# The split of q and k into three bfloat16 parts: the remainder goes from GpSimd to VectorE, the middle part from VectorE to ScalarE

## The chip, the core and the metric

The kernel runs on one core of a Trainium2 chip. The metric is the device time in microseconds (us). A core has TensorE for matrix products (PE, with its weight loads as PEld), VectorE (DVE), ScalarE (ACT), GpSimd (POOL) and queues that issue DMAs (SP's is the one used most). The engines run side by side and meet only at semaphores; each takes its own instructions in the order in which they were written.

## The reference, cut to what matters

One decoder layer over 8 sequences of 256 tokens with 256 features: a retention layer, cross-attention with 16 heads of 16 features, and a mixture of 16 experts. The part that the change touches is the cross-attention's q and k:

```
q = query @ wq + bq                      # 16 heads of 16 features
k = key @ wk + bk
scores = einsum('bqhd,bkhd->bhqk', q, k) # causal mask, softmax(scores / 16), times v
```

The kernel computes the scores from bfloat16 numbers without losing the accuracy of float32: q and k, each with its bias, are written as a sum of three bfloat16 parts, high, middle and low. high is the value rounded to bfloat16, the remainder is value minus high, middle is the remainder rounded, and low is the remainder minus middle. Six products of parts (`COMBOS`) are stacked along the contraction.

The other part that the change touches is the last normalisation before the experts: `x = x + ffn(layernorm(x))`, with rows gathered by expert.

## The kernel before, in words

The eight sequences are taken in four pairs of 512 tokens. First the retention layer runs for the four pairs (`retention`). After the third pair's retention, the projections of pair 0 for the cross-attention are made (`project(0, i)`, ten pieces: 0 to 3 transpose the normalised rows and the context, 4 and 5 are q's two groups of 8 heads, 6 and 7 are k's, 8 and 9 are v). Then one long loop over steps T does the attention. Twelve steps (`BANKS`) are one sequence. In a step TensorE writes one bank of scores (`scores`), and, 15 steps behind, one bank of transposed shifted scores (`shifted`); VectorE takes the maxima of the first (`maxima`), ScalarE the exponential of the second (`exps`), GpSimd zeroes what is above the diagonal (`select`), and TensorE multiplies with the values every third step (`weigh`). After the last step of a sequence its maxima are turned by TensorE (line 1164), negated and split by VectorE (`maxima_rows`, line 825 and 826) and sent by SP's queue into a row of q's stack (`max_rows`).

The order of each engine's queue is written out by hand. The pieces of the next pair are put at the steps `PIECES` = 0, 2, 4, 6, 8, 10, 13, 15, 18, 20 of the pair's 24, so that pieces 4 to 7 stand at 8, 10, 13 and 15; the rest of the split stands at `SPLITS` = 10, 13, 15, 17 and SP's copies at `STACKS` = 13, 14, 15, 17. Pair 1 is thus prepared at T = 0 to 20 (needed from T = 24), pair 2 at T = 24 to 44, and pair 3 at T = 48 to 68. For pairs 1 to 3 all pieces share bank 7, with the turned maxima too; pair 0 alternates between banks 2 and 3. TensorE writes a piece only once the piece before it in that bank has been read (`pieces_read`, or the wait in `project`).

For each of the four groups n of a pair the split goes like this before the change. ScalarE reads the piece from PSUM twice, with the bias: into `qk` in float32 (line 595) and into `parts` 0 in bfloat16 (line 597). GpSimd subtracts the second from the first in place (`rest`, line 460). VectorE rounds that to `parts` 1 (line 790) and subtracts for `parts` 2 (line 791). `qk` has one slot for each of the two groups, so n + 2 waits for n's line 791. SP issues three DMAs for the high part (line 327) and three for the two others (line 332), 24 for a pair.

After the attention of a sequence its epilogue is spread over later steps as visits: VectorE's statistics (visit 2), GpSimd's (variance + eps)^-0.5 (`norm3`, put 9 steps in), VectorE's choice of expert (visit 4, put 12 steps in) and its place (visit 5), GpSimd's scatter to the slots. For sequences 6 and 7 (`LATE` is 6) `norm3` also writes the normalised rows for TensorE itself (`late_rows`, line 481). `norm3` of sequence 6 stands in GpSimd's queue ahead of the last three `select`s (T = 108, 109 and 110), on which TensorE's last `weigh` waits. Then `last_closing` finishes sequence 7, and the experts follow (lines 1386 and 1410).

Of the kernel before, what the change touches and what calls it, by code (L numbers as in the profile page):

```python
# [61 lines left out]
def decoder_layer(nc, x, ctx_in, wq1, wk1, wv1, theta, wq, bq, wk, bk, wv, bv, wo, bo,  # L62
# [6 lines left out]
    with ExitStack() as stack:  # L69
# [173 lines left out]
        pj_pe, pj_act, pj_dve, split_ok = sem("pj_pe"), sem("pj_act"), sem("pj_dve"), sem("split_ok")  # L243
        rest_ok = sem("rest_ok")

# [141 lines left out]
        def _(pool):  # L387
# [68 lines left out]

            def rest(p, n):
                which, g = n // 2, n % 2
                pool.wait_ge(pj_act, 8 * p + 5 + n)
                pool.tensor_tensor(qk[:, g, :], qk[:, g, :], parts[:, which, g, 0, :], ALU.subtract  # L460
                                   ).then_inc(rest_ok, 1)

            def select(b, u, j):
# [8 lines left out]
            def norm3(b):  # L472
                pool.wait_ge(x3_ok, b + 1)
                link(pool.tensor_scalar(var3[:], rec[:, b % 2, :, D + 1:D + 2], EPS, None, ALU.add))
                pool.tensor_tensor(rec[:, b % 2, :, D + 1:D + 2], var3[:],
                                   mhalf[:, 0:2].rearrange("p (q a) -> p q a", a=1), ALU.pow).then_inc(rstd3, 1)
                if b >= LATE:
                    pool.wait_ge(rstd3, b + 1)
                    pool.wait_ge(pj_pe, 10 * (PAIRS - 2 + b % 2) + 2)
                    for q in range(2):  # L480
                        pool.tensor_scalar(late_rows(b)[:, q, :], rec[:, b % 2, q, 0:D], rec[:, b % 2, q, D:D + 1],
                                           rec[:, b % 2, q, D + 1:D + 2], ALU.subtract, ALU.mult).then_inc(late_ok, 1)
# [14 lines left out]
            for p in range(PAIRS):  # L497
                retention(p)
                if p == FIRST_PROJECTED:
                    for n in range(2 * G):  # L500
                        rest(0, n)
            norm2(PAIRS - 1)
            for T in STEPS:
# [4 lines left out]
                for b, v in visits_at(T, POOL_VISITS, POOL_LAST):  # L508
                    if v == NORM:
                        norm3(b)  # L510
                    if v == 5:
                        scatter(b)
                if split_at(T):
                    rest(*split_at(T))
                if rows_at(T - 1):
# [21 lines left out]
        def _(act):  # L537
# [39 lines left out]
            def project(p, i):  # L577
# [7 lines left out]
                else:  # L585
                    which, g = (i - 4) // 2, i % 2
                    n = (2 * p + which) * G + g
                    if n >= G:
                        act.wait_ge(split_ok, n - G + 1)
                    if p >= 1:  # L590
                        act.wait_ge(stack_in[p - 1], STACKED)

                    if p == 0 and i == 4:
                        act.wait_ge(sm_in, 16 * 2 * G)
                    link(act.activation(qk[:, g, :], piece_bank(p, i), ACT.Identity,
                                        bias=cols[:, 1 + which, g:g + 1]))
                    act.activation(parts[:, which, g, 0, :], piece_bank(p, i), ACT.Identity,  # L597
                                   bias=cols[:, 1 + which, g:g + 1]).then_inc(pj_act, 1)

            def exps(b, u, j):  # L600
# [33 lines left out]
            for p in range(PAIRS):  # L634
                retention(p)
                if p == FIRST_PROJECTED:
                    for i in range(10):
                        project(0, i)
            for T in STEPS:
                if sums_at(T - 1) is not None:  # L640
# [4 lines left out]
                if piece_at(T):  # L645
                    project(*piece_at(T))
                for b, v in visits_at(T, ACT_VISITS):
                    if b < B - 1:
                        visit(b, v)
# [27 lines left out]
        def _(dve):  # L677
# [76 lines left out]
            def retention(p):  # L754
# [28 lines left out]
                if 1 <= p <= 2:  # L783
                    for i in range(TPP):
                        apply2(p - 1, i)

            def split(p, n):
                which, g = n // 2, n % 2
                dve.wait_ge(rest_ok, 2 * G * p + n + 1)
                link(dve.tensor_copy(parts[:, which, g, 1, :], qk[:, g, :]))  # L790
                dve.tensor_tensor(parts[:, which, g, 2, :], qk[:, g, :], parts[:, which, g, 1, :], ALU.subtract
# [46 lines left out]
            def visit(b, v):  # L838
# [24 lines left out]
                if v == 4:  # L863
# [12 lines left out]
                    for q in range(2):  # L876
# [10 lines left out]
                    dve.tensor_copy(rec[:, r, :, D + 3:REC].bitcast(U32),  # L887
                                    cst[:, C_TOK + 2 * b:C_TOK + 2 * b + 2].rearrange("p (q a) -> p q a", a=1))
                if v == 5:

# [43 lines left out]
            for p in range(PAIRS):  # L934
                retention(p)
                if p == FIRST_PROJECTED:
                    for i in range(10):
                        if 5 <= i <= 8:
                            split(0, i - 5)
# [4 lines left out]
            for T in STEPS:  # L944
# [12 lines left out]
                if piece_at(T):  # L957
                    project(*piece_at(T))
                if split_at(T):
                    split(*split_at(T))  # L960
# [34 lines left out]
        def _(pe):  # L995
# [96 lines left out]
            def pieces_read(p, i):  # L1092

                p, i = (p, i) if i else (p - 1, 10)
                if i <= 8:
                    pe.wait_ge(pj_act, 8 * p + i)
                else:
                    pe.wait_ge(pj_dve, 4 * p + 2 * (i - 8))

            def project(p, i):  # L1100
# [4 lines left out]
                elif i >= 2:  # L1105
                    pe.wait_ge(pj_act, i - 1)
                if i in (4, 6):
                    pe.wait_ge(pj_act, 8 * p + i - 2)
# [330 lines left out]
POOL_VISITS = {NORM: 9, 5: 17}  # L1439
POOL_LAST = {NORM: 9, 5: 15}  # L1440
LATE = B - 2
SP_VISITS = {3: 11}

PIECES = (0, 2, 4, 6, 8, 10, 13, 15, 18, 20)
SPLITS = (10, 13, 15, 17)
STACKS = (13, 14, 15, 17)
# [96 lines left out]
```

## Time and profile before

| | |
|---|---|
| median of 3 runs | 442.98 us (440.71 to 443.03) |
| the profiled execution | 437.14 us, its span 435.2 us |
| PE busy | 396.5 us, 91% of the span |
| DVE, POOL, ACT busy | 227.7 us, 167.0 us, 153.1 us |
| mean granted TensorE clock | 0.989 of full speed |

The span goes from the first to the last instruction; the profiled execution's time is 1.9 us longer. TensorE is busy most of the time, so the places that count are those where it stood idle and those where it waits for a chain of other engines. Retention and pair 0's projection take the first 77 us, the steps run to about 258 us, the closing of the last sequence to 272 us, and the experts the remaining 163 us.

### The profile page before, as it was taken

The page shows a single profiled execution, that of the slowest core. Times are in us where ns is not written, and L with a number is a line of the kernel's source. Part 1 is how long each engine was busy: PE and PEld are TensorE (multiplying, and loading weights), DVE is VectorE, ACT ScalarE, POOL GpSimd, SP SyncE. Part 2 cuts the span into 40 slices and gives each one's busy share as a digit, 9 for nine tenths or more (in the row PEclk, how much of TensorE's full clock was granted, in tenths as well). Part 3 has the DMA queues.
Part 4 walks back from the last instruction along what each step waited for, and adds up shares of the span by engine and source line. Part 5 has one row for each costly group of instructions (what it writes and reads, how often), then busy time and mean ns, then how long its engine had stood idle before and what let it go on. Part 6 is the DMA issues. An engine that isn't in the chain of part 4 may idle for free.

```text
span 435.2 us, 8373 instructions
## 1 busy us (share of the span) xinstructions
PE 396.5 (91%) x3246; PEld 334.7 (77%) x3246; DVE 227.7 (52%) x624; ACT 153.1 (35%) x315; POOL 167.0 (38%) x250
## 2 busy tenths in 40 slices
PE   8899989887999899979898769999999999999990
PEld 8798658545766677657666548999999999999990
DVE  4689665888568877697786346121322222223110
ACT  3222431344657367636565632212121122122110
POOL 4547561154328556554544645111112211111221
PEclk9999999999999999999999989999999999999996
DMA  7950173737114700281001026699987877881000
GB/s 240 339 143 0 61 193 86 243 84 194 23 44 138 204 28 25 80 230 59 27 26 40 34 56 225 185 383 380 325 275 247 277 236 235 268 266 34 11 20 8
DMA packets 53303, 64.97 MB, mean 149 GB/s; under 512 B 5244, under 2 KB 48173, under 8 KB 53264
## 3 DMA queue, kind: packets, MB, share of 16 engines
q1 hardware_dynamic: 50096, 60.09, 43.7%
q0 software_dynamic: 2304, 3.85, 2.8%
q10 hardware_dynamic: 864, 0.50, 0.4%
q8 instruction: 26, 0.43, 0.4%
q14 instruction: 13, 0.11, 0.1%
HBM read 43.04 MB, written 9.51 MB: 121 GB/s over the span
## 4 chain that ended last, share of the span: by engine, by line
PE 75%; DVE 11%; issue 3%; POOL 3%; SPq 3%; ACT 3%; DMA 1%; DVEq 0%; POOLq 0%; ACTq 0%
PE bank L1410 16%; PE bank L1386 16%; PE bank L1121 5%; PE bank L1207 4%; PE bank L1260 3%; PE bank L1041 2%; PE bank L1051 2%; PE bank L1152 2%; PE bank L1000 2%; PE bank L1398 2%; PE bank L1140 2%; PE bank L1186 2%; PE bank L1117 2%; DVE mx L817 2%; SPq L332 1%
## 5 line engine op out<-in xcount | busy, mean ns | idle before, releaser
L527 POOL DMA_INDIRECT out_dram<-region_q x32 | 29.2, 914 | 125.7 <-DVE region_q L976 120.9
L469 POOL TENSOR_SCALAR_AFFINE_SELECT pT<-pT 128x256 f32<-128x256 f32 (+1 forms) x96 | 47.6, 506 | 47.4 <-ACT pT L605 46.2
L605 ACT ACTIVATE pT<-bank 128x512 f32<-128x512 f32 x96 | 55.9, 595 | 22.6 <-PE bank L1186 11.9
L985 DVE TENSOR_SCALAR region_q<-bank 128x480 f32<-128x480 f32 x16 | 10.5, 657 | 81.9 <-PE bank L1386 81.9
L546 ACT ACTIVATE region_q<-bank 128x320 f32<-128x320 f32 (+1 forms) x40 | 18.7, 470 | 93.8 <-PE bank L1410 59.7
L817 DVE TENSOR_REDUCE mx<-bank 128x2 f32<-128x512 f32 x64 | 42.3, 682 | 2.9 <-PE bank L1152 2.7
L1410 PE MATMUL bank<-region_q,region_k 128*128 128x160 f32 x256 | 36.4, 300 | 0.0
L1386 PE MATMUL bank<-region_q,region_k 128*128 128x160 f32 x256 | 36.1, 299 | 0.0
L668 ACT ACTIVATE region_q<-bank 128x480 f32<-128x480 f32 (+1 forms) x32 | 16.1, 504 | 54.7 <-PE bank L1386 54.7
L1386 PEld LDWEIGHTS bank<-region_q,region_k 128*128 128x128 f32 x256 | 35.2, 190 | 0.0
L1410 PEld LDWEIGHTS bank<-region_q,region_k 128*128 128x128 f32 x256 | 35.0, 190 | 0.0
L1207 PE MATMUL bank<-pT,region_v 128*32 128x128 f32 (+1 forms) x512 | 27.9, 336 | 3.8 <-POOL pT L469 3.8
L546 ACT ACTIVATE oT<-bank 128x256 f32<-128x256 f32 (+1 forms) x41 | 17.1, 417 | 35.7 <-PE bank L1207 31.9
L813 DVE TENSOR_REDUCE mx<-bank 128x4 f32<-128x512 f32 x32 | 21.8, 681 | 8.4 <-PE bank L1143 8.1
L1207 PEld LDWEIGHTS bank<-pT,region_v 128*32 128x32 f32 x512 | 13.5, 109 | 15.0 <-POOL pT L469 5.0
L1186 PE MATMUL bank<-region_q,region_k 98*128 98x256 bf16 x128 | 24.1, 272 | 0.9 <-ACT pT L605 0.9
L1152 PE MATMUL bank<-region_k,region_q 96*128 96x256 bf16 x128 | 24.4, 272 | 0.0
L976 DVE SCALAR_TENSOR_TENSOR region_q<-bank,region_q 80x256 f32<-80x256 f32 x32 | 14.0, 476 | 17.1 <-PE bank L1398 17.1
L834 DVE TENSOR_SCALAR region_q<-region_q 80x256 f32<-80x256 f32 x32 | 11.9, 412 | 20.9 <-DMA region_q<-slots 17.8
L460 POOL TENSOR_TENSOR qk<-qk,parts 128x512 f32<-128x512 f32 x16 | 20.0, 1251 | 6.3 <-ACT parts L597 6.2
L492 POOL DMA_INDIRECT slots<-rec,slot_u x16 | 16.9, 1057 | 10.1 <-DVE slot_u L910 6.1
L1127 PE MATMUL bank<-wv_s,cT 128*128 128x256 f32 x64 | 15.8, 390 | 4.6 <-DVE region_v L802 4.2
(189 smaller groups left out, 853.5 us busy)
## 6 DMA issues: line engine op xcount, KB each, us to landing
region_k<-in_L_ffn_w_dram SPq DMA_DIRECT2D x16, 1024.0 KB, 6.2
region_w<-in_L_ffn_w_dram SPq DMA_DIRECT2D x8, 1024.0 KB, 5.9
region_v<-in_L_ffn_w_dram SPq DMA_DIRECT2D x8, 1024.0 KB, 5.7
region_q<-parts SPq DMA_DIRECT2D x48, 128.0 KB, 2.4
region_k<-parts SPq DMA_DIRECT2D x48, 128.0 KB, 2.4
slots<-blank SPq DMA_DIRECT2D x1, 2600.0 KB, 14.5
region_q<-slots SPq DMA_DIRECT2D x16, 162.5 KB, 5.1
cx<-in_ctx_dram SPq DMA_DIRECT2D x4, 512.0 KB, 4.6
```

The lines of the kernel that those rows point to most:

```text
L469: pool.affine_select(out=view, in_=view, compare_op=ALU.is_ge, fill=0.0, base=0, pattern=[[0, heads], [1, P]], channel_multiplier=-1).then ...
L527: pool.indirect_dma_start(out=out_rows, out_offset=bass.IndirectOffsetOnAxis(ap=xd[:, e % XR, j, D + 3:REC].bitcast(U32), axis=0), in_=yo[ ...
L546: return act.activation(dst, src, ACT.Copy)
L605: act.activation(pT[:, n % 6, :], bank[2 + n % 2], ACT.Exp, scale=1.0 / D ** 0.5).then_inc(exp_ok, 1)
L813: dve.tensor_reduce(mx[:, b % 2, 0, U * u:U * u + U], SCORE_BANK[n % 3].rearrange("p (h k) -> p h k", h=U), AX, ALU.max).then_inc(s_max, 1)
L817: dve.tensor_reduce(mx[:, b % 2, 1, h:h + 2], SCORE_BANK[n % 3].rearrange("p (h k) -> p h k", h=2), AX, ALU.max).then_inc(s_max, 1)
L1121: last = pe.matmul(piece_bank(p, i), (wq_p, wk_p)[which][:, k, g].rearrange("p d h -> p (d h)"), (xT, cT)[which][:, k, :], start=(k == 0), ...
L1152: last = pe.matmul(dst[:, i * S:(i + 1) * S], qst[0:KS, p % 2, h, o + P:o + S], kst[0:KS, p % 2, h, o:o + S], start=False, stop=(i == 1), ...
L1186: last = pe.matmul(dst[:, i * S:(i + 1) * S], kst[:, p % 2, h, o:o + P], qst[:, p % 2, h, o:o + S], start=True, stop=True)
L1207: last = pe.matmul(dst, lhs, rhs, start=(kt_ == 0), stop=(kt_ == 1), skip_group_check=True)
L1386: last = pe.matmul(bank[1 + f // 3][:, (f % 3) * CAP:(f % 3 + 1) * CAP], w1_s[e % WR][:, k, f * P:(f + 1) * P], xdT[:, k, :], start=(k == ...
L1410: last = pe.matmul(bank[4][:, k * CAP:(k + 1) * CAP], w2_s[e % WR][:, f, k * P:(k + 1) * P], hT[:, f, :], start=(f == 0), stop=(f == FT - ...
```

## The change: what it does

- ScalarE no longer writes `qk`. It writes only the high part. It has a new step `middle`, which rounds the remainder to `parts` 1, at the steps `MIDDLES` = 9, 11, 14, 16.
- VectorE has a new step `rest`: one scalar_tensor_tensor per group, (PSUM + bias) - high, into `qk`. It stands in the same step as the piece, after ScalarE's high part, on which it waits.
- VectorE's `split` keeps only the last subtraction, waits for `middle`, and stands at 10, 12, 15, 17.
- GpSimd's `rest` is gone.
- TensorE waits for `rest` too before it overwrites the bank of a q or k piece.
- The normalised rows of sequence 6 are written by VectorE in its visit 4 instead of by GpSimd in `norm3`; sequence 7's stay with GpSimd. `norm3` of sequences 6 and 7 is put 12 steps in instead of 9, behind the last `select` of sequence 7.

```diff
-                if b >= LATE:
+                if b == B - 1:
                     pool.wait_ge(rstd3, b + 1)
...
-                    n = (2 * p + which) * G + g
-                    if n >= G:
-                        act.wait_ge(split_ok, n - G + 1)
...
-                    link(act.activation(qk[:, g, :], piece_bank(p, i), ACT.Identity,
-                                        bias=cols[:, 1 + which, g:g + 1]))
                     act.activation(parts[:, which, g, 0, :], piece_bank(p, i), ACT.Identity,
                                    bias=cols[:, 1 + which, g:g + 1]).then_inc(pj_act, 1)
+
+            def middle(p, n):
+                which, g = n // 2, n % 2
+                act.wait_ge(rest_ok, 2 * G * p + n + 1)
+                copy(parts[:, which, g, 1, :], qk[:, g, :]).then_inc(mid_ok, 1)
...
+            def rest(p, n):
+                which, g = n // 2, n % 2
+                dve.wait_ge(pj_act, 8 * p + 5 + n)
+                if 2 * G * p + n >= G:
+                    dve.wait_ge(split_ok, 2 * G * p + n - G + 1)
+                dve.scalar_tensor_tensor(out=qk[:, g, :], in0=piece_bank(p, 4 + n), scalar=cols[:, 1 + which, g:g + 1],
+                                         in1=parts[:, which, g, 0, :], op0=ALU.add, op1=ALU.subtract
+                                         ).then_inc(rest_ok, 1)
+
             def split(p, n):
                 which, g = n // 2, n % 2
-                dve.wait_ge(rest_ok, 2 * G * p + n + 1)
-                link(dve.tensor_copy(parts[:, which, g, 1, :], qk[:, g, :]))
+                dve.wait_ge(mid_ok, 2 * G * p + n + 1)
                 dve.tensor_tensor(parts[:, which, g, 2, :], qk[:, g, :], parts[:, which, g, 1, :], ALU.subtract
                                   ).then_inc(split_ok, 1)
...
+                    if b == LATE:
+                        dve.wait_ge(pj_pe, 10 * (PAIRS - 2 + b % 2) + 2)
+                        for q in range(2):
+                            dve.tensor_scalar(late_rows(b)[:, q, :], rec[:, r, q, 0:D], rec[:, r, q, D:D + 1],
+                                              rec[:, r, q, D + 1:D + 2], ALU.subtract, ALU.mult).then_inc(late_ok, 1)
...
                 if i <= 8:
                     pe.wait_ge(pj_act, 8 * p + i)
+                    if i >= 5:
+                        pe.wait_ge(rest_ok, 2 * G * p + i - 4)
...
-POOL_LAST = {NORM: 9, 5: 15}
+POOL_LAST = {NORM: 12, 5: 15}
...
-SPLITS = (10, 13, 15, 17)
+MIDDLES = (9, 11, 14, 16)
+SPLITS = (10, 12, 15, 17)
```

## Rows read from the trace of the kernel before

**Rows 1.** Waits of the whole span: who for whom, total us, times, longest.

```profile
PE bank L1207 <- POOL pT L469: 3.8, 2, 3.4
PE bank L1127 <- DVE region_v L802: 4.2, 3, 1.4
```

**Rows 2.** Groups by form: shapes and count | busy us, mean ns | idle before.

```profile
L460 POOL TENSOR_TENSOR qk<-qk,parts 128x512 f32<-128x512 f32 x16 | 20.0, 1251 | 6.3 <-ACT parts L597 6.2
...
L791 DVE TENSOR_TENSOR parts<-qk,parts 128x512 bf16<-128x512 f32 x16 | 12.9, 803 | 0.6
...
L595 ACT ACTIVATE qk<-bank,cols 128x512 f32<-128x512 f32 x16 | 11.0, 687 | 21.8 <-PE bank L1121 20.2 <-DVE parts L791 1.6
L597 ACT ACTIVATE parts<-bank,cols 128x512 bf16<-128x512 f32 x16 | 11.0, 687 | 0.5
...
L790 DVE CAST parts<-qk 128x512 bf16<-128x512 f32 x16 | 9.4, 589 | 13.1 <-POOL qk L460 13.1
```

**Rows 3.** The same view: the forms nearest to the operations that are added.

```profile
L976 DVE SCALAR_TENSOR_TENSOR region_q<-bank,region_q 80x256 f32<-80x256 f32 x32 | 14.0, 476 | 17.1 <-PE bank L1398 17.1
...
L719 DVE TENSOR_SCALAR xn<-xs,mv,rstd 128x256 f32<-128x256 f32 x16 | 8.5, 562 | 0.0
...
L736 DVE TENSOR_TENSOR xs<-xs,bank 128x256 f32<-128x256 f32 x16 | 5.9, 414 | 2.5 <-PE bank L1087 2.5
...
L763 DVE TENSOR_TENSOR xT_low<-bank,xT_high 128x512 fp32r<-128x512 f32 x8 | 5.1, 683 | 0.9 <-ACT xT_high L546 0.9
...
L481 POOL TENSOR_SCALAR xn<-rec 128x256 f32<-128x256 f32 x4 | 4.9, 1224 | 0.2
...
L546 ACT ACTIVATE wv_high<-region_w 128x512 fp32r<-128x512 f32 x1 | 0.6, 647 | 0.0
```

**Rows 4.** Timeline, end of pair 0's projection: start, length, idle before in brackets.

```profile
58.58 1.99 PE L1127 MATMUL bank<-wv_s,cT 128*128 128x256 f32 x8 [0.21 <-ACT parts L597]
...
61.34 1.41 DVE L802 TENSOR_TENSOR region_v<-bank,bv_s 128x256 f32<-128x256 f32 x4
...
62.86 1.10 PE L1085 MATMUL bank<-region_q 128*128 128x256 f32 x4 [1.41 <-issue]
```

**Rows 5.** Timeline, pair 1, from steps 10 and 11 to step 24.

```profile
88.92 0.69 ACT L597 ACTIVATE parts<-bank,cols 128x512 bf16<-128x512 f32 x1
...
89.75 0.38 PE L1164 MATMUL bank<-cst,mx 128*16 128x128 f32 x2 [1.26 <-ACT parts L597]
...
92.31 1.88 SPq L327 DMA_DIRECT2D region_q<-parts  x3
...
106.41 1.90 SPq L332 DMA_DIRECT2D region_k<-parts  x3
...
110.32 0.38 PE L1140 MATMUL bank<-mask_b,ident_b 128*128 128x512 bf16 x1 [0.68 <-DMA region_k<-parts]
```

**Rows 6.** Timeline of ACT, PE and DVE, pairs 2 and 3 (steps 34, 35, 63).

```profile
126.96 0.69 ACT L597 ACTIVATE parts<-bank,cols 128x512 bf16<-128x512 f32 x1
...
128.31 0.38 PE L1164 MATMUL bank<-cst,mx 128*16 128x128 f32 x2
...
185.43 1.41 DVE L790 CAST parts<-qk 128x512 bf16<-128x512 f32 x1
```

**Rows 7.** Timeline, the last steps.

```profile
252.81 0.59 ACT L605 ACTIVATE pT<-bank 128x512 f32<-128x512 f32 x1
...
253.86 2.45 POOL L481 TENSOR_SCALAR xn<-rec 128x256 f32<-128x256 f32 x2
...
256.27 1.35 POOL L469 TENSOR_SCALAR_AFFINE_SELECT pT<-pT 128x512 f32<-128x512 f32 x3
...
257.68 1.27 PE L1207 MATMUL bank<-pT,region_v 128*32 128x256 f32 x16 [3.40 <-POOL pT L469]
...
259.22 0.19 DVE L897 TENSOR_TENSOR ahead<-bank,hot 128x32 f32<-128x32 f32 x1 [3.18 <-PE bank L1287]
```

**Rows 8.** Windows: busy us of each engine, granted clock, DMA share, GB/s.

```profile
258.00:260.00 2.00, 2.00 (x28) 1.34 (x21) 0.68 (x4) 0.38 (x1) 0.00 (x0) 0.50 0.00 1
```

More of the change, by code:

```diff
@@ L243, in decoder_layer @@
         pj_pe, pj_act, pj_dve, split_ok = sem("pj_pe"), sem("pj_act"), sem("pj_dve"), sem("split_ok")
-        rest_ok = sem("rest_ok")
+        rest_ok, mid_ok = sem("rest_ok"), sem("mid_ok")
         s_pe, s_max, m_pe, m_ok = sem("s_pe"), sem("s_max"), sem("m_pe"), sem("m_ok")
@@ L455, in retention @@
                     bias_residual(p - 1)
[L457 to L461, printed above, removed]
             def select(b, u, j):
@@ L498, in _ @@
                 retention(p)
-                if p == FIRST_PROJECTED:
-                    for n in range(2 * G):
-                        rest(0, n)
             norm2(PAIRS - 1)
@@ L512, in _ @@
                         scatter(b)
-                if split_at(T):
-                    rest(*split_at(T))
                 if rows_at(T - 1):
@@ L638, in _ @@
                         project(0, i)
+                        if 5 <= i <= 8:
+                            middle(0, i - 5)
             for T in STEPS:
@@ L646, in _ @@
                     project(*piece_at(T))
+                if split_at(T, MIDDLES):
+                    middle(*split_at(T, MIDDLES))
                 for b, v in visits_at(T, ACT_VISITS):
@@ L937, in _ @@
                     for i in range(10):
+                        if 4 <= i <= 7:
+                            rest(0, i - 4)
                         if 5 <= i <= 8:
@@ L958, in _ @@
                     project(*piece_at(T))
+                if piece_at(T) and 4 <= piece_at(T)[1] <= 7:
+                    rest(piece_at(T)[0], piece_at(T)[1] - 4)
                 if split_at(T):
@@ L1106, in project @@
                     pe.wait_ge(pj_act, i - 1)
+                    if i >= 6:
+                        pe.wait_ge(rest_ok, i - 5)
                 if i in (4, 6):
```

## The prediction

> **What bounds the kernel now.** First the busy shares: TensorE at 91% of the span, VectorE 52%, GpSimd 38%, ScalarE 35%. So an edit on another engine counts only where TensorE waits for it, and the second view is that of the waits, filtered to TensorE and read by stretch. The long ones are few: 3.8 us for GpSimd's `select` before the last `weigh`, 3.4 of it in one piece, and three waits of up to 1.4 us for VectorE's v tiles, one in each of the pairs 1 to 3 [rows 1]. Third, the timeline around these and around each split. Two more places show there: a gap of 1.41 us at the end of pair 0's projection [rows 4], and 0.68 us at step 24, where TensorE waits for the last of SP's copies into the stack [rows 5].
>
> **The change, part by part.** All sums are made on the profiled execution (437.14 us, span 435.2), and carried to the median of 442.98 by the difference.
>
> Prices. Removed for each of 16 groups: one ScalarE read of PSUM, 0.69 us; GpSimd's subtraction, 1.25; VectorE's rounding, 0.59 on the mean [rows 2]. Added: ScalarE's middle part. The nearest row reads 128x512 from SBUF and took 0.65 [rows 3], a neutral swap for the 0.69. VectorE's scalar_tensor_tensor with PSUM and SBUF inputs, 128x512, is not in the trace. Below it stands the tensor_tensor of that size from PSUM, 0.683; above it twice the scalar_tensor_tensor of 256 columns, 0.952; the latter form took 0.476 where a tensor_tensor of 256 took 0.414 [rows 3], so I take 0.683 + 0.06 = 0.74. VectorE's own work grows by 0.15 us a group, 2.4 in all, against the mean of the rounding. Sequence 6's rows cost VectorE 2 x 0.41 = 0.8 (the 0.562 mean of that form is stretched; 2 x 0.562 = 1.1 is the upper end) instead of GpSimd 2.45 [rows 3, 7].
>
> In these rows the rounding has a mean of 0.589 but lasted 1.41 once, beside GpSimd's subtraction [rows 2, 6]. The Trainium skill (SBUF — State Buffer, "Who interferes with whom") says that a VectorE copy in a 2-port mode, or one with two SBUF inputs against a GpSimd read, and a GpSimd operation lock each other out for a whole instruction, and that an instruction with one SBUF input outside these modes does not. The stretched rounding agrees. By that rule the new remainder, with one input in PSUM, is never stretched; by the mean of the old rows it could be. The sum below doesn't need it.
>
> *Pair 0.* Before, TensorE's piece 9 starts at 58.58, when ScalarE has read piece 7 twice after a wait for the `qk` slot; v's last tiles are read at 61.34 to 62.75, after the last split, and TensorE, which has turned its rows meanwhile, starts the retention's last product at 62.86 after 1.41 idle [rows 4]. After: piece 6 waits for high (0.69) and remainder (0.74) in turn instead of two ScalarE reads (2 x 0.69), so it starts within 0.1 of before. ScalarE reads each piece once, and the 1.25 of GpSimd leaves the ring of `qk`, so pieces 7 and 8 follow back to back, and piece 9 starts when piece 8 ends, 0.6 earlier, at 57.95. VectorE is through its four splits by about 58.9 (before 61.4), reads v's first two tiles at once and the last two when piece 9 ends at 59.95, 2 x 0.35 later: 60.7. The retention product starts at about 60.85: -2.0. Bounds: -0.6 if VectorE is as late as before relative to piece 9, -2.4 if the remainder is cheaper. What is late next: SP's copies of pair 0, which end by about 70.4 whatever VectorE does, since SP issues them back to back at 0.6 us each; TensorE wants them at about 72. Covered by 1.5 us.
>
> *Pair 1, steps 8 to 24.* TensorE's turned maxima (line 1164) wait for bank 7. Before, ScalarE's second read ends at 89.61 and line 1164 runs at 89.75. After, ScalarE ends its only read at 88.96, but then VectorE has, ahead of maxima 11, the remainder (0.74), the low part of group 0 (0.7) and the maxima (0.68): line 1164 at 91.0, +1.27. The bound on this is 0.5 to 1.7 (nothing of group 0's low part in the way; all of it plus a dearer remainder). Queued behind it are the shifted row's two DMAs and then all 24 stack copies of pair 1 in SP's queue, which run without a gap from 92.31 and whose last lands at 110.2 [rows 5]. So this delay goes whole to step 24: +1.27. TensorE itself recovers by step 18, since VectorE no longer waits for GpSimd and has no rounding in steps 13, 15 and 17; it would then idle longer at step 24.
>
> *Pairs 2 and 3.* At step 35 ScalarE's second read began at 126.96 and line 1164 at 128.31, held by TensorE's own queue [rows 6]. After: high ends at 126.92, remainder, low part and maxima take 2.1, line 1164 at 129.0: +0.7. SP's copies of these pairs end well before the step that needs them. The delay lies on VectorE, which is full until the v tiles on which TensorE waits 1.4 [rows 1]. In steps 36 to 41 VectorE drops three roundings (3 x 0.45 unstretched) and takes two remainders (2 x 0.74); the third rounding drops out after the last remainder, so at the wait for v's tiles 0.7 + 1.48 - 1.35 - 0.7 is left, where the 0.7 taken off are stretches and the waits for GpSimd: +0.1. Pair 3 loses the same and is rid of one rounding of 1.41 [rows 6]: -0.4. Together -0.3, between -2.5 (all stretched instructions return to their shortest) and +1.4 (nothing recovered, twice). ScalarE's `middle` of the last group waits for VectorE and stands ahead of sequence 0's or 2's gate exponentials; these and the exponentials behind them come later by about a remainder, a low part and a `middle` (2.1 us), which just meets TensorE's shifted scores. Cost nothing, with about 0.1 to spare; without that cover 0.5 a pair.
>
> *The last steps.* Before: GpSimd does `norm3` and sequence 6's rows, 2.45, ahead of the three last `select`s, though the last exponential ended at 253.40; `weigh` starts at 257.68, and VectorE's next instruction waits for TensorE from 256.04 to 259.22 [rows 7]. After: the selects follow their exponentials; the last ends at 253.9, `norm3` at 255.0, in time for VectorE, which uses it just before its last instruction ends at 256.04; `weigh` starts at 254.1. Late next is VectorE: choice of expert till 256.04, then sequence 6's rows 0.8, then line 897 at 256.85 instead of 259.22. ScalarE's copy that lets TensorE go on comes behind the gate exponentials at 257.0, before 259.4. Both give the same: -2.4. Bounds -1.9 (rows at 0.56 each, a little lost elsewhere) and -3.0. The granted clock was 0.50 of full, the lower level, in 258 to 260, after TensorE's idle 3.4 [rows 7, 8]; with that gap cut to two of about 1 it may stay up, but the path then runs over VectorE, so I count nothing.
>
> Sum: -2.0 + 1.27 - 0.3 - 2.4 = -3.4: 433.7 for the profiled execution, 439.6 as a median. The experts' 163 us just start earlier.
>
> **Rivals.** (a) *The middle eats it.* VectorE now waits for ScalarE in the step in which the piece is made, and ScalarE for VectorE one later. If pair 0 gives only 0.6 and pairs 2 and 3 lose 0.7 each: -0.6 + 1.27 + 1.4 - 2.4 = -0.3; with half of that -1.8, median 441.2. For it: the +0.7 is certain to arise. Against it: the roundings go. That the change doesn't do what it says belongs here: TensorE still waits for two readers of a bank in turn, as before.
> (b) *VectorE is freed.* The excess of the stretched roundings over their shortest (16 x 0.16, from 0.589 to 0.43) and the waits for GpSimd vanish, and pairs 2 and 3 give back 1.2 each: -2.0 + 1.27 - 2.4 - 2.4 = -5.5, 437.5. For it: 13.1 us of VectorE's waits for GpSimd [rows 2]. Against it: TensorE stood still for little of that.
> (c) *Slower.* In pairs 1 to 3 each remainder holds VectorE until ScalarE is done, the maxima come late, and with three score banks TensorE stalls: 12 steps x 0.74 = 8.9 on the path, less 2.0 and 2.4: +4.5, 447.5. It decides from the point at which VectorE is more than three banks behind TensorE. Against it: before the change TensorE waits for VectorE only once a pair for over a microsecond [rows 1], so there is slack in front of most maxima.
>
> **How the numbers follow.** Forecast 0.53, (a) 0.25, (b) 0.14, (c) 0.08. Within the forecast case the median lies at 437.9 to 441.4. 0.5% is 2.2 us, about what a measurement of this kernel can tell from no change. Faster by more: nearly all of the forecast case (0.47), (b), and a quarter of (a): 0.67. Slower: (c), 0.08. The rest, 0.25, is within. The range takes in (b) with half a microsecond below it, and (a) to its end: 436.8 to 442.8.
>
> **What would show it.** Right: GpSimd's `select` no more among TensorE's waits at the last `weigh`, and line 897 2.4 earlier against line 1164 of sequence 7; the gap before line 1085 gone; line 1164 of sequence 0 released by VectorE's maxima, and a wait of about 1.5 at step 24 for SP's copies; the remainder at 0.74 in the groups. Wrong: a long wait for line 817 in the steps 12 to 22 or 36 to 46, or `weigh` waiting at the end for something else.

## The result, and the profile after

The changed kernel runs in 436.71 us (median of 15, 434.41 to 438.98) against 440.71 for the kernel before on the same chips (median of 15, 437.96 to 443.83): a ratio of 0.9903, interval [0.9878, 0.9928]. That is -4.0 us by the medians and -4.3 by the ratio, faster by more than 0.5%. The forecast was -3.4 us on a median of 442.98, which came from 3 executions. The direction and the size of the difference held, and the measured 436.71 lies 0.09 us below the stated range of 436.8 to 442.8.

The profiled executions differ by less: spans of 434.2 against 435.2. The forecast for the profiled execution was 433.7 us and it took 436.13, 2.4 more. Both are taken up below.

The page after: engines, busy us, share of the span, instructions.

```profile
PE 399.4 (92%) x3246; PEld 335.8 (77%) x3246; DVE 228.2 (53%) x626; ACT 151.3 (35%) x315; POOL 144.0 (33%) x232
```

GpSimd is rid of 23 us, VectorE's work is the same within 0.5. The groups by form, after (busy, mean ns, idle before) answer to [rows 2, 3]:

```profile
L785 DVE SCALAR_TENSOR_TENSOR qk<-bank,cols,parts 128x512 f32<-128x512 f32 x16 | 12.0, 748 | 12.7 <-ACT parts L581 12.7
L792 DVE TENSOR_TENSOR parts<-qk,parts 128x512 bf16<-128x512 f32 x16 | 11.7, 734 | 0.1
L581 ACT ACTIVATE parts<-bank,cols 128x512 bf16<-128x512 f32 x16 | 11.0, 687 | 21.4 <-PE bank L1135 21.4
L535 ACT ACTIVATE parts<-qk 128x512 bf16<-128x512 f32 x16 | 10.0, 628 | 6.9 <-DVE qk L785 6.9
```

The remainder costs 0.748 (forecast 0.74) and is the same in all sixteen, 0.737 to 0.752, though eight of them run beside a GpSimd instruction. The prediction had left open whether it would be stretched there; it isn't. The low part, which reads two tiles from SBUF, still is: 0.67 to 0.69 in eleven of sixteen, 0.80 to 1.03 in the other five, all of which run beside a GpSimd `select` (so do some of the short ones); its mean went from 0.803 to 0.734. The middle part costs 0.628 (forecast 0.65). The wait for GpSimd is replaced by one for ScalarE of the same total, 12.7 us for 13.1.

I read the traces by landmarks that every version has: the third pair's `scores1` (its last instruction group of line 1065), the first product of line 1085 behind pair 0's projection, the turned maxima of each sequence (line 1164 before, 1178 after), the first scores of step 24, VectorE's line 897 (903 after) of sequence 6, and the first product of the experts. Stretches between them, in us:

```
                  start   to 1085  seq 0's  step 24  seq 2's  seq 3's  seq 4's  seq 5's  seq 7's  line 897  experts  end
                                   1164              1164     1164     1164     1164     1164
before            45.03   17.83    26.89    20.57    17.99    25.45    20.67    25.17    35.46    24.16     13.63    162.35
after             45.46   15.76    28.18    21.15    18.77    24.47    21.43    24.37    35.46    22.37     14.69    162.09
```

### The profile page after: what moved, and what is told of

Its sections match the earlier page's. It is cut to its first block, busy times and chain, and to the rows that moved or that the text cites. A ratio compares the mean times of both kernels' runs of the same rounds, so it can differ in the third digit from the quotient of the medians.

```text
span 434.2 us, 8377 instructions
## 1 busy us (share of the span) xinstructions
PE 399.4 (92%) x3246; PEld 335.8 (77%) x3246; DVE 228.2 (53%) x626; ACT 151.3 (35%) x315; POOL 144.0 (33%) x232
## 4 chain that ended last, share of the span: by engine, by line
PE 77%; DVE 13%; ACT 3%; issue 3%; DMA 2%; SPq 1%; POOL 1%; ACTq 0%; DVEq 0%; POOLq 0%
PE bank L1424 16%; PE bank L1400 16%; PE bank L1135 7%; PE bank L1221 4%; PE bank L1274 2%; PE bank L1051 2%; PE bank L1061 2%; DVE mx L818 2%; PE bank L1166 2%; PE bank L1200 2%; PE bank L1141 2%; PE bank L1154 2%; PE bank L1412 2%; PE bank L1131 2%; DVE parts L792 2%
## 5 line engine op out<-in xcount | busy, mean ns | idle before, releaser
L1200 PE MATMUL bank<-region_q,region_k 98*128 98x256 bf16 x128 | 24.4, 274 | 0.9 <-ACT pT L594 0.9
L486 POOL DMA_INDIRECT slots<-rec,slot_u x16 | 16.6, 1039 | 13.1 <-DMA region_q<-slots 7.6
L785 DVE SCALAR_TENSOR_TENSOR qk<-bank,cols,parts 128x512 f32<-128x512 f32 x16 | 12.0, 748 | 12.7 <-ACT parts L581 12.7
## 6 DMA issues: line engine op xcount, KB each, us to landing
region_q<-slots SPq DMA_DIRECT2D x16, 162.5 KB, 4.7
```

Source lines behind the costliest of these rows:

```text
L1200: last = pe.matmul(dst[:, i * S:(i + 1) * S], kst[:, p % 2, h, o:o + P], qst[:, p % 2, h, o:o + S], start=True, stop=True)
```

## Experiments

**Each part alone.** Four kernels, on the same chip.

`tail_only`: the kernel before with these edits of the change and nothing else.

```diff
-                if b >= LATE:
+                if b == B - 1:
...
+                    if b == LATE:
+                        dve.wait_ge(pj_pe, 10 * (PAIRS - 2 + b % 2) + 2)
+                        for q in range(2):
+                            dve.tensor_scalar(late_rows(b)[:, q, :], rec[:, r, q, 0:D], rec[:, r, q, D:D + 1],
...
-POOL_LAST = {NORM: 9, 5: 15}
+POOL_LAST = {NORM: 12, 5: 15}
```

> The kernel before with the last-steps part of the change alone: sequence 6's rows on VectorE, norm3 of the last two sequences 12 steps in. My theory: TensorE's wait of 3.4 us for GpSimd before the last weigh goes, and -2.4 to -2.9 us (the changed kernel's closing is 2.87 shorter than before between the first weigh wait and line 897), ratio 0.9935 to 0.9945. Rival (the gain comes from the split): nothing here, ratio 1.000.

Measured: ratio 0.9929 [0.9894, 0.9963], just below the forecast's 0.9935 to 0.9945, which the interval holds. But its profiled execution had a span of 438.9, longer than the one before. The stretch from sequence 7's line 1164 to line 897 is 21.28 instead of 24.16: -2.88. The next one, to the experts, is 17.78 instead of 13.63: +4.15. Sequence 7's stretch is 37.03 instead of 35.46, +1.6 behind a fall of the granted clock at 213.4. This was one of the slowest executions (440.99 us, the median of 12 is 438.35), so +4.15 is not what the kernel loses as a rule. In the stretch to the experts a wait stands that the kernel before doesn't have there. VectorE in `tail_only` (start, length, idle before):

```profile
265.59 0.73 DVE L834 TENSOR_SCALAR region_q<-region_q 80x256 f32<-80x256 f32 x2 [3.39 <-DMA region_q<-slots]
```

These are expert 0's rows. Their read is issued by ScalarE's queue; the DMA queues in `tail_only`, in order of issue:

```profile
257.85 0.38 SPq L310 DMA_DIRECT2D region_v<-in_L_ffn_w_dram  x1
258.27 1.46 SPq L313 DMA_DIRECT2D region_v<-in_L_ffn_w_dram  x1
...
258.55 0.35 ACTq L631 DMA_DIRECT2D region_q<-slots  x1
```

and in the kernel before:

```profile
258.99 0.38 SPq L310 DMA_DIRECT2D region_v<-in_L_ffn_w_dram  x1
259.41 0.47 SPq L313 DMA_DIRECT2D region_v<-in_L_ffn_w_dram  x1
```

where the read of the slots had gone at 256.06. Expert 1's weights, 2 MB, wait for the last `weigh` alone. The change brings that forward, so now they start before the read, which is 162.5 KB. Issues in 250 to 266: KB each, median us to landing, first the kernel before, then the changed kernel:

```profile
region_q<-slots ACTq DMA_DIRECT2D x1, 162.5 KB, 2.4
```

```profile
region_v<-in_L_ffn_w_dram SPq DMA_DIRECT2D x2, 1024.0 KB, 7.2
...
region_q<-slots ACTq DMA_DIRECT2D x1, 162.5 KB, 5.8
```

In `tail_only` it is 7.0, and TensorE, short of work, then goes through 268 to 274 at a granted clock of 0.50, the lower level.

`pair0_only`: the new split for pair 0, the old one for pairs 1 to 3. Both splits' functions are there (GpSimd's is called `pool_rest`), and each asks which pair it is:

```diff
             def middle(p, n):
                 which, g = n // 2, n % 2
+                if p >= 1:
+                    return
...
             def split(p, n):
...
+                if p >= 1:
+                    dve.wait_ge(rest_ok, 2 * G * p + n + 1)
+                    link(dve.tensor_copy(parts[:, which, g, 1, :], qk[:, g, :]))
+                else:
+                    dve.wait_ge(mid_ok, 2 * G * p + n + 1)
```

> The kernel before with the new split for pair 0 only; pairs 1 to 3 keep GpSimd's remainder, and the closing is as before. Theory: the 1.41 us gap before the retention's last product (line 1085) goes and that product starts 2.0 us earlier against line 1065 of pair 2; nothing takes it back, so -2.0 us, ratio 0.9955. Rival: pair 1's copies in SP's queue, or a lower clock, take it back: 1.000.

Measured: 0.9961 [0.9926, 0.9996]. The stretch to line 1085 is 15.76 instead of 17.83, -2.07, and the next ones are as before (26.89, 20.64, 18.00). The theory holds. In its profiled execution +1.6 came in sequence 7's stretch (37.02), behind a fall of the clock at 210.5, as in `tail_only`.

`pairs123_only`: the reverse, with the changed kernel's steps.

```diff
-                if p >= 1:
+                if p == 0:
...
-SPLITS = (10, 13, 15, 17)
+SPLITS = (10, 12, 15, 17)
```

> The kernel before with the new split for pairs 1 to 3 only. Theory: the turned maxima of sequence 0 come 1.3 us later (VectorE has remainder, low part and maxima ahead of them), and SP's 24 copies carry this to step 24; pairs 2 and 3 lose 0.75 at steps 35 and 59 and get it back by the v tiles. +1.0 to +1.9 us in all, the upper end with the lower clock after step 11, ratio 1.002 to 1.004. Rival (VectorE freed from GpSimd gains in every pair): -2 us, 0.995.

Measured: 0.998 [0.9946, 1.0013]; neither sign is excluded. The landmarks are clear where the time is not: sequence 0's line 1164 28.19 instead of 26.89 (+1.30), step 24 21.17 (+0.6), then +0.78, -0.97, +0.77, -0.80. Half of the theory stands: these are the delays forecast. Their sum, +1.7 here, doesn't show as a time (440.83 against 441.31 by the medians), and the next section says what may stand against it.

`split_only`: the changed kernel without the three edits of `tail_only`.

```diff
-                if b == B - 1:
+                if b >= LATE:
...
-POOL_LAST = {NORM: 12, 5: 15}
+POOL_LAST = {NORM: 9, 5: 15}
```

> The changed kernel with the closing as before (GpSimd's norm3 9 steps in and sequence 6's rows on GpSimd): the new split in all four pairs. Theory: pair 0's -2.0 and the others' +1.3 to +1.9: -0.7 to 0, ratio 0.998 to 1.000. Rival (the split carries the whole gain): 0.990.

Measured: 0.9934 [0.99, 0.9968], between the two theories and against mine, which allowed 0.998 at the lowest. The stretches are those of the parts (15.77, 28.20, 18.78, 24.47, 21.44, 24.37), the closing is that of before (24.34, 13.64). So by the landmarks the theory's terms are there and the time is 3 us less than they say; the next section gives what is known of it. The ratios of the parts multiply to 0.987 (`tail_only`, `pair0_only`, `pairs123_only`), against 0.9903 for the whole; with intervals of 0.7% each, the times can't settle how the parts add up.

**The closing's new collision.** `slots_first` is the changed kernel, `tail_slots_first` is `tail_only`, both with one wait more in SP's queue:

```diff
                     if b == B - 1:
+                        sp.wait_ge(xd_in[0], 16)
                         load_w(1)
```

> The changed kernel, with SP waiting for the read of expert 0's slots before it issues the 2 MB of expert 1's weights. In the changed kernel the last weigh comes earlier, so those weights are issued 0.7 us ahead of the slots' read instead of 2.9 behind it, and the read lands in 5.8 us (7.0 with the last-steps part alone) instead of 2.4. Theory: it lands in 2.4 again, VectorE's wait of 2.0 for it goes, and the stretch from line 897's instruction to the first expert goes from 14.7 to 13.6 or less: -1 us. Rival (the read is hidden, the stretch was longer through the clock alone): it stays within 0.3 of 14.7.

> The kernel before with the last-steps part alone and with SP waiting for the slots' read before expert 1's weights. Theory: the stretch from line 897's instruction to the first expert, 17.8 us without the wait, goes to 13.6, as in the kernel before; ratio to before 0.9935 at least. Rival: expert 1's weights, now issued later, are late for expert 1 and TensorE waits there: the stretch from the first expert to the end grows by over 0.5.

Measured: 0.9885 [0.9841, 0.993] and 0.9918 [0.9885, 0.995]. The stretch to the experts is 13.63 and 13.73 (14.69 and 17.78 without the wait; 14.7 to 17.8 in all five profiled executions that have the new closing and not the wait), and from there to the end it took 162.6 and 162.5, within the 162.0 to 163.1 of the executions without the wait, so expert 1's weights are not late. The read in `slots_first`:

```profile
region_q<-slots ACTq DMA_DIRECT2D x1, 162.5 KB, 2.5
```

In these stretches the DMA's landing was the cause; both rivals fall. As times the two differ from the versions without the wait by less than their intervals (0.0018 and 0.0011), so what the late read costs in the mean execution is not shown.

**The order at step 11.** `split_at_11` is the changed kernel with

```diff
-SPLITS = (10, 12, 15, 17)
+SPLITS = (11, 12, 15, 17)
```

> The changed kernel with VectorE's low part of group 0 at step 11, behind the maxima and the turned maxima, instead of step 10. Theory: VectorE's 0.7 goes from in front of line 1164, which comes 0.6 to 0.7 earlier at steps 11, 35 and 59 (from the retention's product to sequence 0's line 1164: 28.2 to 27.5; from step 24 to sequence 2's: 18.8 to 18.1); of the first, SP's queue carries all to step 24. The other two are partly given back, as VectorE has the same work before the v tiles. -0.7 to -1.5 us. Rival (what stands in front is the wait for ScalarE): no change.

Measured: 0.9891 [0.9845, 0.9938]. Sequence 0's line 1164 27.59 instead of 28.18 (-0.59), sequences 2 and 4's 18.05 and 20.71 (-0.72 each), of which the first gives back 0.57 by the v tiles (25.04) and the second nothing (24.36). The landmarks are as expected; as a time 0.9891 can't be told from the changed kernel's 0.9903. Its profiled execution lost 4.2 us again to the slots' read (landing in 7.1, to the experts 17.80 instead of 13.6).

**The lower clock behind step 11.** `warm_at_11`:

```diff
             def maxima_turned(b, T):
+                if b == 0:
+                    for _ in range(20):
+                        pe.matmul(bank[4][:, 0:P], ones_b[:], ones_b[:], start=True, stop=True)
```

> The changed kernel with 20 small products on ones, into a bank that is free, put into TensorE's queue before the turned maxima of sequence 0, where it stands idle for 2.4 us and where its granted clock then falls to the lower level for some 4 us. Theory: the clock stays at the upper level in 90 to 96, and step 24 comes 0.3 to 0.6 earlier after line 1164 (21.15 us in the changed kernel, 20.6 before). Rival (SP's queue sets step 24 alone): no change, 21.15.

Measured: 0.99 [0.9859, 0.994]. The granted clock is 1.00 in all of 88 to 96, and step 24 comes 21.04 after line 1164, not 20.6. My theory falls: SP's queue and the landing of its last copy set step 24. Two executions had no lower clock there without these products: `slots_first` with 20.71 and `after_again` (below) with 21.13; with it the first execution of the changed kernel took 21.15. So that stretch varies by 0.4 for a reason that isn't the clock. Over all 14 profiled executions it is 20.57 to 21.13 in the ten without a fall there and 20.98 to 21.43 in the four with one; a share of up to 0.3 for the clock isn't excluded.

**All together, and a repetition.** `combo` is the changed kernel with the edits of `slots_first` and `split_at_11`; `combo_pool_rows` is `combo` with the rows of sequence 6 back on GpSimd behind the later `norm3` (`if b >= LATE:` again, and no rows in VectorE's visit 4). The last two are the two kernels once more, with no edit.

> The changed kernel with both findings: SP waits for the slots' read before expert 1's weights, and VectorE's low part of group 0 stands at step 11. If the two add up: line 1164 of sequence 0 0.6 earlier, the stretch from step 24 to the end of the steps 1.4 shorter net of 0.6 given back, and the closing's stretch to the first expert 13.6 instead of 14.7 (17.8 in the worst execution): -2.0 against the changed kernel, ratio to before 0.985. Rival (they meet the same slack): as slots_first alone, 0.989.

`combo`: 433.26 us, 0.981 [0.9776, 0.9845] to the kernel before, below both kernels and in an interval that doesn't touch the changed kernel's. The stretch to the experts is 13.63, as forecast. The gain is larger than forecast (0.985, just outside the interval): its profiled span is 2.6 below the changed kernel's first, for a forecast of 2.0, and the ratios differ by 4 us. Its mean granted clock is 0.990, against 0.9865 for the changed kernel; whether that is the rest of the gain is not shown.

> As combo, but sequence 6's rows stay on GpSimd, behind the last selects (2.45 us there, needed only in the closing). Theory: what the last steps gained came from the place of norm3 in GpSimd's queue, not from the engine that writes the rows: from line 1164 of sequence 7 to line 897's instruction 20.5 to 21.3 us against 21.3 with the rows on VectorE, time as combo or up to 0.7 less. Rival (the rows have to leave GpSimd): that stretch grows to 22 or more, or the scatter of sequence 6 becomes late and the time is 1 us up.

`combo_pool_rows`: 434.74 us, 0.9846 [0.9797, 0.9895]. Line 897 comes 21.08 after sequence 7's line 1164, so the rows needn't leave GpSimd: the place of `norm3` in the queue is what counted. The stretch to the experts was 16.12, with the granted clock at 0.50 to 0.78 in 256 to 264; whether that belongs to this order or to this execution is open, and the intervals of the two kernels overlap. Nothing shown makes one engine the better choice for the rows.

> The changed kernel once more, for its stretches in another execution. Theory: the stretches up to sequence 0's line 1164 and from step 24 to the end of the steps repeat within 0.05 us, while the closing (14.7 from line 897 to the first expert) lies anywhere from 13.6 to 17.8, by when the slots' read lands. Rival (14.7 is fixed): it repeats within 0.1.

`after_again`, 436.27 us: 15.77, 28.20, then 18.77, 24.46, 21.43, 24.37, all within 0.03 of the first execution. The stretch to the experts is 15.53, with the slots' read landing in 6.7. The theory holds.

> The kernel before once more. Its profiled execution of 437.14 was the fastest seen so far, 3.6 below its median of 15. Theory: steps with a wait on no DMA repeat, and the spread comes as jumps of 1.6 us in single sequences at the lower clock and from the first 45 us; here the same stretches as before plus one or two such jumps. Rival (the whole kernel drifts by a constant factor): all stretches longer by the same share.

`before_again`, 442.25 us, span 440.3: 17.83, 26.89 and 18.00 repeat, and two stretches are far off: sequence 3's 27.16 instead of 25.45 and sequence 5's 26.85 instead of 25.17, +1.7 each. Three more are longer by less: step 24 by 0.4, line 897 by 0.3, the experts by 0.45. The windows (PE, PEld, DVE, ACT, POOL busy, granted clock, DMA share, GB/s) of `before_again`:

```profile
144.00:146.00 2.00, 1.43 (x12) 0.88 (x9) 1.90 (x8) 0.65 (x2) 0.96 (x3) 1.00 0.76 200
146.00:148.00 2.00, 0.66 (x2) 0.57 (x3) 2.00 (x6) 0.54 (x1) 1.70 (x2) 0.85 0.75 210
148.00:150.00 2.00, 2.00 (x6) 1.61 (x5) 1.07 (x3) 0.00 (x0) 0.85 (x2) 0.50 0.90 252
```

and the first kernel's first execution at the same place:

```profile
144.00:146.00 2.00, 1.18 (x9) 0.88 (x9) 1.94 (x5) 0.81 (x2) 1.32 (x2) 1.00 0.74 205
146.00:148.00 2.00, 1.34 (x6) 1.21 (x7) 1.97 (x6) 0.00 (x0) 1.70 (x3) 1.00 0.81 216
148.00:150.00 2.00, 2.00 (x25) 1.25 (x24) 1.26 (x4) 0.06 (x1) 0.17 (x1) 1.00 0.91 239
```

The engine idles for the v tiles in both; in one execution the clock then falls to the lower level and the group of eight products behind it takes 3.68 us instead of 1.99. TensorE in `before_again`, and then in the first execution:

```profile
147.34 3.68 PE L1127 MATMUL bank<-wv_s,cT 128*128 128x256 f32 x8 [1.43 <-DVE region_v L802]
```

```profile
146.66 1.99 PE L1127 MATMUL bank<-wv_s,cT 128*128 128x256 f32 x8 [1.43 <-DVE region_v L802]
```

This is no constant factor, so that rival falls. The theory was right on the jumps. The first 45 us differ by only 0.3 between these two, but by 1.5 over the 14 executions (44.87 to 46.36), before anything that the change touches.

## Why the prediction was right and wrong

*The step that failed* is the carrying of the sum from the profiled execution to a median: "carried to the median of 442.98 by the difference". That difference, 5.84 us, was taken as a property of the kernel. It is 3.57 for the kernel before (437.14, and 440.71 in 15 executions) and 0.58 for the changed one (436.13 and 436.71). The base came from 3 executions; 440.7 to 441.6 came out of every later comparison. On 440.71 the sum of -3.4 gives 437.3, the same range would be 434.5 to 440.5, and the interval around the measured ratio of 0.9903 holds the forecast's own 0.9923. A range built around a base has to carry the base's spread too, which was 5.9 us from the fastest to the slowest of the 15 executions; mine carried only the uncertainty of the edits.

That -4.0 to -4.3 came out near -3.4 is in part luck. In the profiled executions the forecast was -3.4 and the difference is -1.0. The missing 2.4 is, by the landmarks: +0.6 at step 24 (1.86 in all for 1.27), +1.1 by a fall of the clock in the closing, less the 0.5 by which the closing was better than worked out, +1.1 by the late read of the slots, +0.4 in the first 45 us, -0.3 in the experts. The last two lie in parts that the change doesn't touch. What brings the medians further apart than that is not in the sum at all: it goes with the clock, and is taken up under pairs 2 and 3.

*Pair 0*: forecast -2.0, measured -2.07. TensorE before its retention product, after; the 1.41 of [rows 4] is gone:

```profile
59.52 1.60 DVE L803 TENSOR_TENSOR region_v<-bank,bv_s 128x256 f32<-128x256 f32 x4
...
61.22 1.10 PE L1095 MATMUL bank<-region_q 128*128 128x256 f32 x4
```

*Pair 1*: forecast +1.27, measured +1.29. The rows after, which answer to [rows 5], show the three VectorE instructions in the order given, and TensorE behind them:

```profile
87.39 0.75 DVE L785 SCALAR_TENSOR_TENSOR qk<-bank,cols,parts 128x512 f32<-128x512 f32 x1 [1.67 <-ACT parts L581]
88.06 0.68 DVE L792 TENSOR_TENSOR parts<-qk,parts 128x512 bf16<-128x512 f32 x1
...
88.66 0.69 DVE L818 TENSOR_REDUCE mx<-bank 128x2 f32<-128x512 f32 x1
89.40 0.39 PE L1178 MATMUL bank<-cst,mx 128*16 128x128 f32 x2 [2.44 <-DVE mx L818]
```

The delay does reach step 24 whole: from line 1085 to it took 48.88 to 49.62 in the six executions with the new order at step 11 (mean 49.29) and 47.46 to 47.97 in the five with the old one (mean 47.71), +1.6. The 0.3 above the delay itself lies within the spread of that landing. I had said that a wait of about 1.5 would stand at step 24. It does where the clock stayed up behind step 11: 1.88, 1.79 and 1.46 in `after_again`, `warm_at_11` and `slots_first`. In the changed kernel's first execution the clock fell there, TensorE itself came later by over 1 us, and only 0.59 of the wait is left (0.69 and 0.52 in `pairs123_only` and `split_only`, which fell as well). First the changed kernel, then `after_again`:

```profile
110.55 0.38 PE L1154 MATMUL bank<-mask_b,ident_b 128*128 128x512 bf16 x1 [0.59 <-DMA region_k<-parts]
```

```profile
110.91 0.38 PE L1154 MATMUL bank<-mask_b,ident_b 128*128 128x512 bf16 x1 [1.88 <-DMA region_k<-parts]
```

*Pairs 2 and 3*: forecast +0.7 at line 1164 each, +0.1 and -0.4 in the end. Measured +0.78 - 0.98 = -0.20 and +0.76 - 0.80 = -0.04. The row that answers to [rows 6]:

```profile
129.32 0.39 PE L1178 MATMUL bank<-cst,mx 128*16 128x128 f32 x2 [0.61 <-DVE mx L818]
```

Together -0.24 for -0.3. What I had no term for are the jumps of +1.7. They came in both of the sequences 3 and 5 in 2 of the 5 profiled executions whose pairs 1 to 3 have the old split (`before_again`, `tail_slots_first`), and in none of the 9 with the new one (before this change 25.17 to 25.47 without a jump, after it 24.36 to 25.06). Such falls also came elsewhere, with either split: +1.6 in sequence 7's stretch in `tail_only` and `pair0_only` (old split) and in `pairs123_only` (new), +1.4 in sequence 2's in `combo_pool_rows` (new). Between step 24 and sequence 7 that makes six falls in the five executions with the old split and two in the nine with the new one, some 1.6 us less on the mean. It would turn the +1.7 of `pairs123_only` into about nothing.

The record has a second number for this, the mean granted clock of every execution, profiled or not. It goes with the time: of 35 executions of the kernel before on one chip, the six at 0.989 took 437.65 to 438.52 us, the nine at 0.973 and 0.974 took 442.77 to 445.82. The kernel before has 0.980 in the mean of these 35, its profiled execution had 0.989; the changed kernel has 0.9865 in the mean of its 15, its profiled one 0.981. So the one profiled execution of before was among the best and that of the changed kernel below its own mean, and it fits that they differ by 1.0 where the medians differ by 4.0. Of the gain in the mean clock, the new split for pairs 1 to 3 gives the smaller part (0.982 in `pairs123_only` against 0.980; 0.983 in `split_only` against 0.980 in `pair0_only`) and the last-steps part the larger (0.9865 in `tail_only` against 0.980; the changed kernel's 0.9865 against 0.983 in `split_only`). I had counted nothing for the clock. That the splits' order and `norm3`'s place cause these differences is argued: no experiment set a fall off or held it off in pairs 2 and 3 or in the closing.

*The closing*: forecast -2.4 up to line 897, measured -2.88 in `tail_only`, and 21.1 to 21.3 in every execution with the new closing but the three named next, against 23.8 to 24.4 in the five with the old one. In all of those five the clock fell around the 3.4 us wait for `select`; of the nine with the new closing, five show no fall from 250 to 275. In the stretch to the experts that fall costs 0 to 0.45 (13.63 to 14.08 with it, 13.63 to 13.73 without a fall and with the read first). In the changed kernel's profiled execution 1.1 of it was lost to the lower clock in 244 to 248, and `slots_first` (22.11) and `combo` (22.27) lost 0.8 and 1.0 at the same place:

```profile
244.00:246.00 2.00, 2.00 (x20) 0.86 (x18) 0.68 (x2) 1.00 (x2) 1.77 (x3) 0.50 0.00 0
246.00:248.00 2.00, 1.52 (x16) 1.11 (x8) 0.64 (x2) 0.83 (x2) 1.68 (x3) 0.71 0.18 63
```

The mechanism is as told: `select` no longer stands among TensorE's waits at the last `weigh`, since the last of them now waits only for its exponential, and VectorE's line 903 starts when its rows are done. The last `select` and the last `weigh` in the changed kernel, the second with no idle time before it:

```profile
254.53 0.41 POOL L463 TENSOR_SCALAR_AFFINE_SELECT pT<-pT 128x256 f32<-128x256 f32 x1 [0.71 <-ACT pT L594]
...
255.28 0.86 PE L1221 MATMUL bank<-pT,region_v 128*32 128x256 f32 x16
```

Line 903 came 0.5 earlier than worked out, 0.16 of it because the row instructions overlap with each other and with line 903, 0.24 in the cast (line 880 before, 881 after), which no longer runs beside GpSimd's rows. First the kernel before, then the changed one:

```profile
255.26 0.41 DVE L880 CAST gsm<-topi 128x2 f32<-128x2 uint32 x1
```

```profile
256.32 0.17 DVE L881 CAST gsm<-topi 128x2 f32<-128x2 uint32 x1
256.53 0.19 DVE L882 TENSOR_TENSOR hot<-cst,gsm 128x32 bf16<-128x32 f32 x1
...
257.42 0.18 DVE L903 TENSOR_TENSOR ahead<-bank,hot 128x32 f32<-128x32 f32 x1
```

The Trainium skill (SBUF — State Buffer, "Who interferes with whom") has VectorE's casts among what can be locked out by a GpSimd operation, and then for its whole length. The pair of rows agrees in that the cast is stretched, and not in the length: it ends at 255.66, and the GpSimd instruction that it ran beside at 256.31.

*What I missed*: that the earlier last `weigh` releases 2 MB of weights, and that these now run ahead of a read on which VectorE's queue waits. It gives back 1.1 in the changed kernel's profiled execution, 1.9 in its second, 4.15 in `tail_only`; the times of the kernels with and without the wait differ by only 0.5 to 0.8 us, within their intervals. I had listed what is late next on the engines and not followed who else waits for the same semaphore. `slots_first` shows the mechanism.

*Rivals*. (c) is out: TensorE's waits for VectorE's maxima come to 2.44 at step 11, 0.6 at 35 and 59, and the 0.65 at step 23 that stood there before. (a), the middle eating the gain, is out by pair 0's -2.07 and the -0.24. (b), VectorE freed, gave 437.5 as a median, nearest to the measured 436.71, but only through the base: on 440.71 it gives 435.2 and the forecast 437.3. Its mechanism isn't there either: the waits for GpSimd (13.1 us) turned into waits for ScalarE (12.7), and pairs 2 and 3 gave back 0.24 in all, not 1.2 each.

## What to carry to other kernels

When a step is brought forward, list every queue that waits for its semaphore, DMA queues above all, and ask what their transfers will now run ahead of: a large prefetch should wait for the small read that is on the path. In a handed step (ScalarE writes, VectorE subtracts) put only what the next engine waits for in front of it, and what has time behind. And compare kernels by stretches between landmarks in several executions: here those that hold neither a DMA's landing nor a fall of the clock repeated within 0.03 us, where the whole time spread by over 1%. Beside them set the mean clock of the profiled execution against that of all the others: it tells whether the trace that is read is a typical one.

## What the hardware showed that I had not expected

- The same idle time can end with the clock up or down. With TensorE idle for 2.4 us at step 11, the clock was at the lower level afterwards in three executions (the changed kernel's first, `pairs123_only`, `split_only`) and stayed up in two (`after_again`, `slots_first`); with 1.8 us idle, in the three with the low part at step 11, it fell in one (`split_at_11`) and stayed up in two; in the five with the old order, idle for 1.3 us there, it never fell. Yet it fell behind 1.43 us of idle time before the v tiles. A fall cost 0.8 to 1.1 us in the closing up to line 897 and 1.4 to 1.7 in a sequence's stretch; behind step 11 it used up over 1 us of the time for which TensorE would have stood idle before step 24, and added at most 0.3 to the stretch, since that step waits for a DMA.
- A read of 162.5 KB lands in 2.4 to 2.6 us when it is issued ahead of 2 MB of weights, and in 5.8 to 7.1 us (five executions) if these were issued some 0.7 us before it, though on another queue.
- SP's 24 copies of pair 1 start to be issued 2.56 to 2.57 us after line 1164 in all 14 executions. The last is issued after 17.95 to 18.52 and lands after 20.43 to 21.29; step 24 starts 0.13 us behind that landing.
